# Attention and Fourier filter on one image per core: the inverse transform's PSUM banks sorted by even and odd columns

### What is the reference?

```python
x = x + L0(_gn(x))   # attention over 1024 tokens, 768 channels, 12 heads
x = x + L1(_gn(x))   # the Fourier filter; the change is in its last step
def L1(x, w1, b1, w2, b2):                       # x: 8 x 768 x 32 x 32, f32
    xv = x.reshape(B, 8, 96, H, W)
    xf = rfft2(xv, norm='ortho')                 # complex, 32 x 17 frequencies
    xr, xi = complex_mul(xr, xi, w1) + b1
    mask = sqrt(xr * xr + xi * xi + 1e-08) > 0.01
    xr, xi = complex_mul(xr * mask, xi * mask, w2) + b2
    return irfft2(xr + 1j * xi, s=(H, W), norm='ortho')
```

### Which lines change?

An item's two sums no longer share a bank: the even columns go to bank 0, the odd ones to bank 1, and par chooses the half of the bank. The even sum has its own semaphore (i_even). ScalarE copies the even columns, from when i_even is raised; VectorE reads the odd ones from PSUM. Before an item's even sum TensorE waits for ScalarE's copy of the item before it, and before its odd sum for VectorE's un of the item before it; until now it waited once, for un of two items before. The last subtraction in the lower half of the last tile is done by VectorE, not by GpSimd.

```diff
--- before.py
+++ after.py
@@ -1129,6 +1129,7 @@
         a_mm, a_out, sq_done, mag_done, sum_done = sem("f_a_mm"), sem("f_a_out"), sem("f_sq_done"), sem("f_mag_done"), sem("f_sum_done")
         h_hi, h_lo = sem("f_h_hi"), sem("f_h_lo")
         b_mm, y_hi, y_lo = sem("f_b_mm"), sem("f_y_hi"), sem("f_y_lo")
+        i_even = sem("f_i_even")
         i_mm, so_done, un_done, add_top, add_low = sem("f_i_mm"), sem("f_so_done"), sem("f_un_done"), sem("f_add_top"), sem("f_add_low")
         group = flt.group
         group.ps = ps_i[:, 0, :]
@@ -1197,7 +1198,7 @@
 
         @block.tensor
         def _(pe):
-            for q, n in ((f_mm, FI), (a_mm, 4 * QB), (b_mm, BI), (i_mm, EI)):
+            for q, n in ((f_mm, FI), (a_mm, 4 * QB), (b_mm, BI), (i_mm, EI), (i_even, EI)):
                 pe.sem_inc(q, n)
 
             def turned(k, n):
@@ -1266,8 +1267,8 @@
                     pe.wait_ge(y_lo, after(k, BI, BN * min(QB - 1, ((t + 1) * P - 1) // BS) + BN - 1))
                 if k == 0 and t == 0 and par == 0:
                     pe.wait_ge(c_lo, 3)
-                pe.wait_ge(un_done, after(k, EI, 2 * t + par - 2))
                 for kp in range(2):
+                    pe.wait_ge((so_done, un_done)[kp], after(k, EI, 2 * t + par - 1))
                     c = 4 * par + (par + kp + 1) % 2
                     tiles = [(c, slice(0, P)), (c + 2, slice(0, P))]
                     if kp == 0:
@@ -1275,10 +1276,10 @@
                     q = 0
                     for c, rows in tiles:
                         for a, e in ((0, 0), (0, 1), (1, 0)):
-                            mm = pe.matmul(ps_i[:, par, kp * QUAD:(kp + 1) * QUAD], y[rows, a, c, t * P:(t + 1) * P], di[rows, e, c, :],
+                            mm = pe.matmul(ps_i[:, kp, par * QUAD:(par + 1) * QUAD], y[rows, a, c, t * P:(t + 1) * P], di[rows, e, c, :],
                                            start=(q == 0), stop=(q == 3 * len(tiles) - 1))
                             q += 1
-                mm.then_inc(i_mm, 1)
+                    mm.then_inc((i_even, i_mm)[kp], 1)
 
             for k, what, j, n in STEPS:
                 if what == "F":
@@ -1348,10 +1349,10 @@
                         op = act.activation(y[32 * q:32 * (q + 1), 0, KCH - 1, cs], src[0:2 * REST, q % 2, :], ACT.Copy)
                     op.then_inc(y_hi, 1)
 
-            def odd_columns(k, t, par):
-                act.wait_ge(i_mm, after(k, EI, 2 * t + par))
+            def even_columns(k, t, par):
+                act.wait_ge(i_even, after(k, EI, 2 * t + par))
                 act.wait_ge(un_done, after(k, EI, 2 * t + par - 2))
-                act.activation(so[:, par, :], ps_i[:, par, QUAD:2 * QUAD], ACT.Copy).then_inc(so_done, 1)
+                act.activation(so[:, par, :], ps_i[:, 0, par * QUAD:(par + 1) * QUAD], ACT.Copy).then_inc(so_done, 1)
 
             def split_inverse(n):
                 cs = slice(3 * n, 3 * n + 3)
@@ -1368,7 +1369,7 @@
                 if what == "B":
                     second(k, j, n)
                 if what == "E":
-                    odd_columns(k, j, n)
+                    even_columns(k, j, n)
                 if what == "T" and k + 1 < TURNS:
                     turned(k + 1, n)
                 if what == "G" and k == 0 and j == 6:
@@ -1432,10 +1433,11 @@
 
                 e = 2 * t + par
                 dve.wait_ge(so_done, after(k, EI, e))
+                dve.wait_ge(i_mm, after(k, EI, e))
                 if k + t > 0:
                     dve.wait_ge(add_low, 2 * (k * QT + t - 1) + par + 1)
-                even = ps_i[:, par, 0:QUAD].rearrange("p (h w) -> p h w", w=W // 2)
-                odd = so[:, par, :].rearrange("p (h w) -> p h w", w=W // 2)
+                even = so[:, par, :].rearrange("p (h w) -> p h w", w=W // 2)
+                odd = ps_i[:, 1, par * QUAD:(par + 1) * QUAD].rearrange("p (h w) -> p h w", w=W // 2)
                 dst = un[:, par, :].rearrange("p (h s w) -> p h s w", s=2, w=W // 2)
                 dve.tensor_tensor(dst[:, :, 0, :], even, odd, ALU.add)
                 dve.tensor_tensor(dst[:, :, 1, :], even, odd, ALU.subtract).then_inc(un_done, 1)
@@ -1444,6 +1446,10 @@
                     dve.wait_ge(add_top, 2 * (k * QT + t) + 1)
                 top = x1[:, k * QT + t, 0:HALF]
                 dve.tensor_tensor(top, top, un[:, par, :], ALU.add).then_inc(add_top, 1)
+                if (k, e) == (TURNS - 1, EI - 1):
+                    dve.wait_ge(add_low, 2 * (k * QT + t) + 1)
+                    low = x1[:, k * QT + t, HALF:N]
+                    dve.tensor_tensor(low, low, un[:, par, :], ALU.subtract).then_inc(add_low, 1)
 
             for k, what, j, n in STEPS:
                 if what == "F":
@@ -1490,9 +1496,8 @@
                         cs = slice(3 * n, 3 * n + 3)
                         pool.wait_ge(c_hi, n + 1)
                         pool.tensor_tensor(di[:, 1, cs, :], raw[:, cs, :], f(di[:, 0, cs, :]), ALU.subtract).then_inc(c_lo, 1)
-                for t in range(QT):
-                    for par in range(2):
-                        low_half(k, t, par)
+                for e in range(EI - (k == TURNS - 1)):
+                    low_half(k, *divmod(e, 2))
 
 
 def build(nc, x, w_qkv, b_qkv, w_proj, b_proj, w1, b1, w2, b2, member_in, ident_in, df_in, di_in, out):
```

### What does the profiler show before the change?

The page is one execution under the profiler, slowest core; times in us unless marked ns, Lnnn a source line. Parts: engine busy times, 40 slices in busy tenths (PEclk is TensorE's granted clock), DMA queues, the critical chain, the costliest instruction groups (busy, mean ns, idle before and its releaser), DMA issues.

```text
span 635.0 us, 8837 instructions; the slowest of 8 cores (629.4 to 635.0 us)
## 1 busy us (share of the span) xinstructions
PE 609.0 (96%) x3179; PEld 503.2 (79%) x3179; DVE 444.8 (70%) x646; ACT 386.1 (61%) x634; POOL 124.6 (20%) x141
## 2 busy tenths in 40 slices
PE   6999999999999999999999999999989888899996
PEld 5889999888877777777777777777768687899985
DVE  4764233554378878878888888975956779786775
ACT  2454232323378898898899889898720245855761
POOL 3100000000030220222021010020744048324015
PEclk9999999999999999999999999999998898899999
DMA  8276978672468485386467347000440070032002
GB/s 241 62 217 224 252 208 220 206 211 109 143 167 223 107 192 118 77 192 143 102 142 181 85 102 150 19 17 19 147 140 0 1 209 25 16 103 86 1 2 99
DMA packets 62018, 78.74 MB, mean 124 GB/s; under 512 B 10100, under 2 KB 44788, under 8 KB 61848
## 3 DMA queue, kind: packets, MB, share of 16 engines
q1 hardware_dynamic: 60104, 72.76, 42.7%
q0 software_dynamic: 1872, 5.43, 3.2%
HBM read 51.83 MB, written 26.29 MB: 123 GB/s over the span
## 4 chain that ended last, share of the span: by engine, by line
PE 76%; DVE 8%; ACT 7%; issue 4%; POOL 2%; DMA 1%; POOLq 0%; SPq 0%; ACTq 0%; DVEq 0%
PE a_ps L586 16%; PE a_ps L589 8%; PE a_ps_m L191 6%; PE a_ps L237 6%; PE a_ps L238 5%; PE a_ps L721 5%; PE a_ps L719 5%; PE a_ps L720 5%; PE f_ps_b L1259 4%; PE f_ps_i L1278 4%; PE f_ps_f L1223 3%; PE f_ps_a L1241 3%; PE p_ps L1058 3%; ACT x L248 2%; POOL p_wl L972 2%
## 5 line engine op out<-in xcount | busy, mean ns | idle before, releaser
L225 DVE TENSOR_REDUCE a_mx<-a_ps_m 128x1 fp32r<-128x1024 f32 x96 | 117.1, 1220 | 31.0 <-PE a_ps_m L191 31.0
L265 DVE TENSOR_TENSOR a_pl<-x,xt 128x1024 fp32r<-128x1024 f32 x96 | 117.9, 1228 | 17.0 <-ACT xt L256 15.7
L248 ACT ACTIVATE x<-a_ps 128x1024 f32<-128x1024 f32 x96 | 98.0, 1021 | 26.0 <-PE a_ps L238 24.1
L256 ACT ACTIVATE xt<-x 128x1024 fp32r<-128x1024 f32 x96 | 101.7, 1059 | 2.8
L586 PE MATMUL a_ps<-vd,xt 128*128 128x512 f32 x288 | 88.4, 395 | 0.0
L237 PE MATMUL a_ps<-a_q,a_k 128*128 128x512 f32 x192 | 76.2, 397 | 0.0
L719 PE MATMUL a_ps<-xt,vd 128*128 128x512 f32 x192 | 75.4, 393 | 0.5 <-ACT x L283 0.5
L721 PE MATMUL a_ps<-a_pl,vd 128*128 128x512 f32 x192 | 75.6, 394 | 0.0
L720 PE MATMUL a_ps<-xt,vd 128*64 128x512 f32 x192 | 75.5, 393 | 0.0
L238 PE MATMUL a_ps<-a_q,a_k 128*128 128x512 f32 x192 | 75.3, 392 | 0.0
L586 PEld LDWEIGHTS a_ps<-vd,xt 128*128 128x128 f32 x288 | 54.7, 191 | 12.0 <-issue 0.3
(11 more groups left out here) (170 smaller groups left out, 1061.8 us busy)
## 6 DMA issues: line engine op xcount, KB each, us to landing
qk_scr<-x SPq DMA_DIRECT2D x24, 512.0 KB, 3.1
a_q<-qk_scr SPq DMA_DIRECT2D x36, 256.0 KB, 5.8
a_k<-qk_scr SPq DMA_DIRECT2D x36, 256.0 KB, 6.4
wp<-in_L_conv_w_qkv SPq DMA_DIRECT2D x8, 768.0 KB, 6.9
v_scr<-x SPq DMA_DIRECT2D x24, 256.0 KB, 3.5
vd<-v_scr SPq DMA_DIRECT2D x12, 512.0 KB, 8.2
w_scr<-xt POOLq DMA_DIRECT2D x8, 509.2 KB, 4.1
rb<-rec_scr SPq DMA_DIRECT2D x12, 256.0 KB, 3.7
```

The costliest lines, as they stand in the source:

```text
L225: dve.reduce_max(att.mx[:, r, c:c + 1], att.ps_m[:, :], axis=AX.X).then_inc(att.max_read, 1)
L248: act.activation(att.prob[:, s % RP, :], att.ps_s[:, s % RS, :], ACT.Exp, scale=1 / math.sqrt(D)).then_inc(att.exp_done, 1)
L256: act.activation(att.ph[:, s % RP, :], att.prob[:, s % RP, :], ACT.Copy).then_inc(att.hi_done, 1)
L265: dve.tensor_tensor(att.pl[:, w, :], att.prob[:, w, :], f(att.ph[:, w, :]), ALU.subtract).then_inc(att.lo_done, 1)
```

### How long did it take before?

| | |
|---|---|
| measured, median of 3 runs | 637.24 us (636.95 to 638.44) |
| profiled execution, span of its slowest core | 635.0 us (all cores: 629.4 to 635.0) |
| busy: TensorE, VectorE, ScalarE, GpSimd | 96%, 70%, 61%, 20% of the span |
| chain that ended last: TensorE, VectorE, ScalarE, issue, GpSimd | 76%, 8%, 7%, 4%, 2% |
| inverse matmuls (L1278) in that chain | 4% |
| mean granted TensorE clock of the slowest core | 0.985 |

### What happened to the run time?

Change in run time: +1.8%.

The changed kernel took 648.35 us (median of 6 runs, 646.72 to 665.07) against 635.98 us for the kernel before on the same chip; the ratio is 1.0183, with a 95% interval of 1.0159 to 1.0207 (the run at 665.07 us, in which one die ran at a lower clock than the other, is not in it). By that ratio it is slower by about 11.6 us, four times as much as was forecast. The profiled execution took 649.3 us; its slowest core is core 5, with a span of 647.5 us.

What follows compares the result with a forecast made beforehand. TensorE was taken to set the pace where the change acts, busy 96% of the span; three new waits of 3.6 us less 0.8 us saved at the end gave +2.8 us, so 639.9 us, 638.3 to 641.2 in 8 of 10 cases.

Steps and rivals of the forecast that it cites:

- the three new waits: Inverse transforms, TensorE waiting for ScalarE's copy of the item before: 1.35, 0.86 and 1.35 us, 3.6 us that stay.
- the term for the clock: TensorE behind the waits: the forecast names no clock change and takes about 0.156 us per inverse matmul.
- the first turn's two waits: First turn's inverse transforms: TensorE waits for ScalarE's copy 1.35 us at item 1 and 0.86 us at the last item.
- wait of the odd bank for VectorE: Before an item's odd sum: VectorE's sums of the neighbour end before the nine even matmuls (about 1.4 us), adding nothing.
- The end: After the last matmul, before the last store: 0.4 + 0.4 = 0.8 us saved by the copy and the last lower half.
- The copy off the chain: Behind the last matmul: ScalarE's copy (0.38 us) leaves the chain, saving 0.4 us.
- the lower half on VectorE: Last tile: lower half moves from GpSimd to VectorE behind its upper half, 1.4 us instead of 1.8, saving 0.4 us.
- the net: Whole kernel: new waits of 3.6 us less 0.8 us saved at the end, +2.8 us.

### Why was the prediction wrong?

The direction was right and the waits were in the right places, but the size was not: 639.9 us (638.3 to 641.2) was forecast, 648.35 us was measured. Here an item is the 15 matmuls of one inverse transform, 9 for the even and 6 for the odd columns; each of the two turns has six, items 0 to 5.

**Main cause.** The change makes TensorE stand idle for 1.23 us in the inverse transforms of the second turn, until ScalarE has copied the even columns of the item before, and on most cores this short gap lets TensorE's granted clock fall from 1.00 (2.4 GHz) to 0.50 (1.2 GHz) for the 16 us behind it. The stretch from the first inverse item of that turn to the last matmul took 18.25 us before; after, it took 19.71 us on the two cores that kept their clock and 27.0 us on the six that did not. So the gap costs 1.5 us and the clock 7.3 us. This is shown, not argued: with that one wait put into the kernel before and nothing else changed, the time was 649.4 us (ratio 1.0189), as much as with the whole change. There the clock stayed down even longer, up to the last matmul, and the stretch took 30.0 to 30.3 us on six cores and 19.78 us on the two that kept their clock. In the changed kernel, with the wait kept but filled by nine matmuls that nobody reads, the clock stayed at 1.00 there and the time was 642.4 us; with the wait removed through two other banks it was 640.8 us; with all three waits removed, and the rest of the change kept, it was 635.2 us (ratio 0.9977, 0.9960 to 0.9995).

The Trainium skill, page "TensorE: Matmul & The Clock Gate", section "HAM oscillation — how this bites in real kernels", says that a TensorE that keeps stopping between bursts of matmuls is put back to half its clock and starts each burst cold. The direction agrees with these traces, where a single gap of 1.23 us ahead of busy work was enough on six of eight cores.

**The step that failed.** The prediction added up the three new waits of TensorE for ScalarE's copies (1.35, 0.86 and 1.35 us) to 3.6 us and said that they stay. It took a wait for its own length and the clock for constant, so the term for the clock was nothing, where it measured 7.3 us in the second turn. The page before had a clue: the granted clock was at 8 tenths in four slices between 476 and 556 us. The trace before had the very case. On core 2, in a stretch without other gaps, TensorE stood idle for 1.26 us at 474.45 us; some 2 us later the clock fell, and a matmul of 512 columns took 0.63 us instead of 0.39. The rows of the timeline, then windows (us; busy time and count of PE, PEld, DVE, ACT, POOL; granted clock; DMA share; GB/s):

```profile
474.45 0.94 PE L105 MATMUL p_ps_g<-p_parts,same 128*128 128x2 f32 x7 [1.26 <-DVE p_parts L113]
...
475.57 0.39 PE L1058 MATMUL p_ps<-p_oh,p_wl 128*128 128x512 f32 x1
...
476.61 0.63 PE L1058 MATMUL p_ps<-rb,p_wh 128*128 128x512 f32 x1
```

```profile
474.00:476.00 2.00, 1.55 (x10) 1.46 (x11) 0.89 (x6) 0.06 (x1) 0.17 (x1) 1.00 0.00 0
476.00:478.00 2.00, 2.00 (x7) 1.53 (x6) 0.40 (x3) 0.00 (x0) 0.00 (x0) 0.59 0.00 0
478.00:480.00 2.00, 2.00 (x7) 1.57 (x6) 0.00 (x0) 0.00 (x0) 0.00 (x0) 0.56 0.00 0
480.00:482.00 2.00, 2.00 (x14) 1.79 (x13) 0.46 (x3) 0.21 (x1) 0.00 (x0) 1.00 0.00 0
```

These rows show that a wait of this length can bring the clock down; it did so on all three cores of this trace (2, 5 and 7) where that gap took more than 1.2 us. They do not give the price: here the clock was back after some 3 us, behind the change only after some 16.

**The waits themselves** were sized well. In the second turn item 1 starts 4.89 us after item 0 instead of 3.50 us: 1.39 us, where 1.35 was forecast. For the first turn's two waits together the forecast was 2.2 us. On the two cores whose item 0 there took 2.58 us (core 2 after, core 1 before) item 1 starts 1.39 us later behind item 0, and the last item 0.90 us later behind the one ahead of it: 2.3 us. From item 0 to the last item it is 2.6 us (22.62 against 20.04), as 0.3 us more lie between items 1 and 2; the kernel without any of the waits has 0.2 of these too. That a wait of the odd bank for VectorE adds nothing was right as well: no trace shows one.

**The first turn** had the same danger at its item 1. There the clock fell on two of eight cores in the trace after and on three of eight in the run with the filled second wait, and cost these five 1.6 to 6.0 us. As the time is that of the slowest core, a fall on any one of them counts. The falls are seen in these two traces. It fits that removing the first turn's waits as well took the time from 640.8 to 635.2 us: of these 5.7 us the waits themselves are 2.3 (from item 0 to the last item 22.74 against 20.40 us, core 0 of both traces). That the clock is the rest is argued, as the one trace with the first turn's waits alone shows no fall there.

**The end** was sized too small: 0.8 us was forecast and 1.4 us came, from 6.13 to 4.73 us between the last matmul and the end of the span. The copy off the chain gave 0.4 (VectorE starts 0.09 us behind the last matmul, where before ScalarE's copy stood between them and it started 0.46 us behind) and the lower half on VectorE 0.5 (1.33 us behind un instead of 1.85), about as forecast. Another 0.5 us lies behind the last addition (2.55 us to the end of the span instead of 3.07), which the prediction held for fixed. The last store leaves 0.1 us behind the last addition and lands in about 2.0 us in both kernels; behind it SyncE waited 0.6 to 0.8 us for TensorE's queue before and 0.2 us after, on all eight cores. Why that became shorter was not tested.

**The sum.** Where the clock stayed, the net nearly held: 2.6 + 1.5 - 1.4 = 2.7 us, where 2.8 was forecast (added to the 637.24 us of the kernel before this gives 640.0 us, where the forecast says 639.9). It held with two errors that cancel in part, as the waits cost 4.1 us instead of 3.6 and the end gave 1.4 instead of 0.8. Core 7 of the changed kernel, whose clock fell in neither turn, ended at 632.2 us, inside the range of the cores before (629.4 to 635.0). The range of 638.3 to 641.2 us had no room for the clock at all.

**Still open.** Why the clock stayed down for some 16 us in the changed kernel and, with the wait alone in the kernel before, up to the last matmul, 25 us behind the wait, was not settled. Nor was why it fell on some cores and not on others.

### What carries over to other kernels?

A new wait on a TensorE that is busy almost without a gap has two prices: its own length, and the risk of running at half the clock behind it, which here was five times the first (7.3 against 1.5 us in the second turn). So before a wait is put into the stream of matmuls, look for free banks that make it unnecessary (two banks idle at that time were enough here), and in a forecast give the clock's fall a case and a price of its own. Look in the trace before for a gap of the same length and for the clock behind it. What a fall costs per us is read there (here nearly half a us for each us at the lower clock: 7.3 for some 16), but not how long it lasts, which here was from some 3 us to more than 20. When TensorE's busy time grows with the same number of matmuls, look at the granted clock by windows and on every core before anything else.

The reason for the new waits is that items share banks. The Trainium skill, page "PSUM — Partial Sum Buffer", section "PSUM bank collisions raise a hardware error", asks for semaphores between engines by bank and quadrant, not by address; no run here shows such a collision.

### What did the runs show of the hardware?

- In the second turn one gap of TensorE of 1.23 to 1.32 us (the new wait), in a stretch where it was otherwise busy, brought the granted clock from 1.00 to 0.50 on 12 of 16 cores (six of eight in each of two traces). On the other four, with the same gap, it stayed at 1.00.
- With the same gap the outcome differed by core: in the second turn the stretch had only two lengths in the trace after, 19.71 and about 27.0 us, with nothing between.
- A gap near 475 us, in code that no kernel changed, differs in length from core to core. Over the 48 cores of all six traces, the clock fell behind it on 10 of 18 cores where it took 1.19 to 1.58 us, on the one where it took 2.46 us, and on none of the 29 where it took at most 1.11 us. These are counts of this case, not a limit.
- In the first turn the same gap of 1.23 us brought the clock down only on cores that were at full clock, or nearly so, ahead of it. Over three traces with that gap, the clock fell on 5 of the 7 cores whose item 0, just ahead, took at most 2.51 us (at the full clock it takes 2.34 to 2.40), and on none of the 17 whose item 0 took 2.58 us or more, as part of it ran at the clock of 0.50. These are counts of 24 cores, not a rule.
- Matmuls whose result nobody reads kept the clock up: with nine of them, 1.25 us, in the gap of the second turn, the clock was 1.00 on all eight cores behind it.
